# Two-layer network on one core: how the softplus rows of the recurrence reach all 128 partitions

**Trace summary.** One profiled execution on the slowest core, in us unless ns is written; L12 is line 12 of the kernel. 1 busy time (PEld: TensorE's weight loads), 2 busy tenths in 40 slices (PEclk: granted clock), 3 DMA queues, 4 the chain that ended last, 5 costly groups with the idle time before them and its releaser, 6 DMA issues. The chain is left out here.

```text
span 2992.4 us, 32223 instructions
## 1 busy us (share of the span) xinstructions
PE 2660.6 (89%) x9905; PEld 1219.1 (41%) x9906; DVE 1345.3 (45%) x2107; ACT 761.4 (25%) x1567; POOL 744.2 (25%) x789
## 2 busy tenths in 40 slices
PE   6779989989988697888988797979799899999987
PEld 2233443443444233433433343334344355555543
DVE  5738538539521355446534654465130122222237
ACT  1021231131121134423423352334100011111122
POOL 5416217227110211031003202210053022222245
PEclk7679989999989797989789889979899999999998
DMA  9000040040030200000010001000632156655446
GB/s 316 0 14 4 0 141 4 0 127 1 1 112 28 109 1 15 27 20 15 1 47 0 14 1 46 1 14 1 227 137 88 40 171 200 220 195 186 151 121 192
DMA packets 124357, 223.62 MB, mean 75 GB/s; under 512 B 10880, under 2 KB 63104, under 8 KB 124256
## 3 DMA queue, kind: packets, MB, share of 16 engines
q1 hardware_dynamic: 98656, 138.29, 14.1%
q0 software_dynamic: 25600, 83.91, 8.3%
HBM read 208.41 MB, written 88.08 MB: 99 GB/s over the span
## 5 line engine op out<-in xcount | busy, mean ns | idle before, releaser
L519 DVE TENSOR_TENSOR_SCAN h<-ps,u 128x512 f32<-128x512 f32 x256 | 302.9, 1213 | 56.5 <-POOL u L476 56.3
L476 POOL TENSOR_TENSOR u<-xpT,dbc 128x512 f32<-128x512 f32 x224 | 276.9, 1267 | 132.0 <-ACT dbc L430 131.3
L1973 PE MATMUL ps_expert<-w_gu,rowsT 128*128 x768 | 268.6, 494 | 4.9 <-DMA w_dn<-in_w_dn 4.9
L814 PE MATMUL ps<-w_qkv,x_inT 128*128 128x512 f32 x384 | 182.1, 632 | 52.7 <-PEq L1492 27.8
L1993 PE MATMUL ps_expert<-w_dn,hT_exp 96*128 x384 | 180.8, 593 | 0.6 <-DVE hT_exp L2032 0.6
L936 POOL TENSOR_TENSOR sq<-sq,r_rows 128x1024 f32<-128x1024 f32 x16 | 37.6, 2348 | 553.5 <-DVE r_rows L963 553.5
L1973 PEld LDWEIGHTS ps_expert<-w_gu,rowsT 128*128 128x128 f32 x768 | 139.7, 192 | 84.3 <-issue 7.8
L998 DVE TENSOR_TENSOR sq<-sq 128x1024 f32<-128x1024 f32 (+3 forms) x128 | 105.6, 835 | 137.0 <-POOL sq L945 137.0
L1250 DVE TENSOR_REDUCE nmx<-ps 128x2 f32<-128x256 f32 (+3 forms) x128 | 105.5, 824 | 114.6 <-PE ps L1085 113.4
L1180 ACT ACTIVATE pr<-ps,nmx 128x128 f32<-128x128 f32 (+3 forms) x256 | 120.7, 522 | 129.4 <-DVE nmx L1250 129.4
L2069 POOL DMA_DIRECT2D expert_out<-y_exp x96 | 52.3, 545 | 351.4 <-ACT y_exp L2047 345.0
(11 more groups left out here) (271 smaller groups left out, 4300.9 us busy)
## 6 DMA issues: line engine op xcount, KB each, us to landing
w_gu<-in_w_gu SPq DMA_DIRECT2D x96, 768.0 KB
w_dn<-in_w_dn SPq DMA_DIRECT2D x96, 384.0 KB
expert_rows<-zeros SPq DMA_DIRECT2D x4, 6144.0 KB, 25.8
rows<-expert_rows POOLq DMA_DIRECT2D x96, 256.0 KB, 3.1
expert_out<-y_exp POOLq DMA_DIRECT2D x96, 256.0 KB, 2.3
x_inT<-x3T SPq DMA_DIRECT2D x5, 1024.0 KB, 5.6
x_inT<-in_xT SPq DMA_DIRECT2D x4, 1024.0 KB, 5.8
x<-in_x SPq DMA_DIRECT2D x4, 1024.0 KB, 6.6
```

Of the source, the lines that this page charges most:

```text
L476: nc.gpsimd.tensor_tensor(A.u[:, i % RING, :], A.xpT[:, c, :], A.dbc[:, s % 2, :], ALU.mult).then_inc(sem["product"], 1)
L519: nc.vector.tensor_tensor_scan(A.h[:, i % HRING, :], decay_ps[:, c, s:s + 1].to_broadcast([P, S]), A.u[:, i % RING, :], 0.0, ALU.mult, ALU ...
L814: last = nc.tensor.matmul(st.ps[:, bank, :], st.xT_in[:, k, j * P:(j + 1) * P], st.w_qkv[:, k, n * E:(n + 1) * E], start=(k == 0), stop=(k ...
L1973: last = nc.tensor.matmul(ps[:, 2 + p, 0:2 * INNER], rowsT[:, p, k, :], w_gu[:, bass.ds(at, 1), k, :].rearrange("p a n -> p (a n)"), start ...
```

**Starting point.**

| | before |
|---|---|
| time, median of 3 runs | 2996.81 us (2986.12 to 2998.99) |
| the profiled execution's own time | 2993.94 us |
| its span in the trace, mean granted clock of TensorE | 2992.4 us, 0.903 |
| PE busy | 2660.6 us, 89% |
| DVE busy | 1345.3 us, 45% |
| ACT busy | 761.4 us, 25% |
| POOL busy | 744.2 us, 25% |
| DMA | 223.62 MB, mean 75 GB/s |

**Reference program.**

```python
def _L0_attn_ref(x, proj_in_w, proj_in_b, proj_out_w, proj_out_b, A, B_w, C_w, D_param):
    BATCH, SEQ, EMBED, STATE = (4, 512, 512, 16)
    x_proj = x @ proj_in_w.T + proj_in_b
    delta = jax.nn.softplus(x_proj @ B_w.T)          # one row of 512 tokens for each of 16 states
    sigA = jax.nn.sigmoid(A)
    def step(h, inp):
        x_t, d_t = inp
        h = h * sigA + x_t[:, :, None] * d_t[:, None, :]
        y_t = h.sum(axis=1) @ C_w.T + D_param * x_t
        return (h, y_t)
    ...
    return y @ proj_out_w.T + proj_out_b + x

x = _layernorm(x + _L0_attn_ref(...), axis=-1)        # recurrence
x = _layernorm(x + _L0_xattn_ref(...), axis=-1)       # attention over ctx_512
x = _layernorm(x + _L0_ffn_ref(...), axis=-1)         # two experts, both computed, one chosen per token
... # second layer: polynomial attention, softmax attention, 32 routed experts
```

**Modification.** The 16 rows of delta are stored to a DRAM tensor by SyncE; SyncE waits for that store, and then loads each row back with one DMA that writes it to all 128 partitions. Four buffers (`DRING`) hold the spread rows instead of two, each with a semaphore of its own; the load of state s waits until the products of state s-4 are done. The TensorE product and the ScalarE copy of each state go, and VectorE's own products read the row from SBUF instead of PSUM. The masked bias of the ffn has one buffer instead of two, so its ScalarE step waits for GpSimd's step before. The new code of SyncE stands in `mix_sync` behind the loads of the batch, so a later batch's loads, and what `weave` plans behind them, are issued after the rows of the batch before.

```diff
@@ -255,14 +255,15 @@
 
 
 MIX_COUNT = {"xT_loaded": 16, "x_loaded": 16, "ctx_loaded": 16, "doubled": NT, "x_biased": NT, "xp_psum": KC, "xp_ready": KC, "z_psum": 1,
-             "soft": 3, "delta_ready": 1, "decay_placed": 1, "kvT_psum": 1, "kvT_ready": 1, "kv_psum": 1, "kv_ready": 1,
-             "spread_psum": STATE, "spread_copied": STATE, "product": 0, "own_product": 0, "scanned": STATE * KC,
+             "soft": 3, "delta_ready": 1, "delta_stored": 16, "decay_placed": 1, "kvT_psum": 1, "kvT_ready": 1, "kv_psum": 1, "kv_ready": 1,
+             "product": 0, "own_product": 0, "scanned": STATE * KC,
              "summed": STATE, "sums_ready": 1, "y_psum": KC, "y_ready": KC, "out_psum": NT,
              "mix_psum": 1, "mix_ready": 1, "sim_psum": NT, "sim_stats": NT, "sim_var": NT, "sim_rstd": 2 * NT,
              "sim_gamma": NT, "sim_affine": NT, "sim_max": NT, "sim_exp": NT, "sim_recip": NT,
              "row_ready": 2 * NT, "stats_ready": 2 * NT, "var_ready": 2 * NT, "rstd_ready": 4 * NT, "x_ready": 2 * NT,
              "xt_psum": 2 * NT, "xt_ready": 2 * NT}
 HRING = 8
+DRING = 4
 Y_BANKS = (1, 2, 3, 0)
 
 
...
@@ -322,29 +323,7 @@
                                 start=False, stop=True, tile_position=(96, 0))
     last.then_inc(sem["kv_psum"], 1)
 
-    def spread(s):
-        if s == 0:
-            pe.wait_ge(sem["delta_ready"], nth("delta_ready", b, 1))
-        if s == 1:
-            pe.wait_ge(sem["kvT_ready"], nth("kvT_ready", b, 1))
-        if s >= 2:
-            pe.wait_ge(sem["spread_copied"], nth("spread_copied", b, s - 1))
-            by_dve = (s - 1) * KC - shared_out((s - 1) * KC)
-            pe.wait_ge(sem["own_product"], nth("own_product", b, by_dve))
-        nc.tensor.matmul(st.ps[:, 1 + s % 2, :], st.ident[0:STATE, s:s + 1].to_broadcast([STATE, P]), A.delta[:, :],
-                         start=True, stop=True).then_inc(sem["spread_psum"], 1)
-
-    yield base + M.spread(0)
-    spread(0)
-    yield base + M.spread(1)
-    spread(1)
     for s in range(STATE):
-        if s + 2 < STATE and s:
-            yield base + M.spread(s + 1)
-            spread(s + 1)
-        if s == STATE - 2:
-            yield base + M.spread(s + 1)
-            spread(s + 1)
         yield base + M.total(s)
         if s == 0:
             pe.wait_ge(sem["kv_ready"], nth("kv_ready", b, 1))
...
@@ -358,7 +337,7 @@
         yield base + M.y(c)
         if c == 0:
             pe.wait_ge(sem["sums_ready"], nth("sums_ready", b, 1))
-            pe.wait_ge(sem["spread_copied"], nth("spread_copied", b, STATE))
+            pe.wait_ge(sem["kvT_ready"], nth("kvT_ready", b, 1))
         nc.tensor.matmul(st.ps[:, Y_BANKS[c], :], st.w_c[:, c * P:(c + 1) * P], A.sums[:, :],
                          start=True, stop=True).then_inc(sem["y_psum"], 1)
     for k in range(KC):
...
@@ -422,12 +401,6 @@
     act.wait_ge(sem["kv_psum"], nth("kv_psum", b, 1))
     nc.scalar.activation(A.kv[:, :, :], st.ps[:, 3, :].rearrange("p (j c) -> p j c", j=NT), ACT.Copy
                          ).then_inc(sem["kv_ready"], 1)
-    for s in range(STATE):
-        yield base + M.spread(s) + 0.5
-        act.wait_ge(sem["spread_psum"], nth("spread_psum", b, s + 1))
-        if s >= 2:
-            act.wait_ge(sem["product"], nth("product", b, shared_out((s - 1) * KC)))
-        nc.scalar.activation(A.dbc[:, s % 2, :], st.ps[:, 1 + s % 2, :], ACT.Copy).then_inc(sem["spread_copied"], 1)
     for time in rstd_steps(nc, st, A.norm, sem, act, 2 * NT * b, lambda j: base + M.row(j)):
         yield time
     if b >= 2:
...
@@ -470,10 +443,10 @@
             if by_vector(i):
                 continue
             yield base + M.scan(i) - 1.4
-            pool.wait_ge(sem["spread_copied"], nth("spread_copied", b, s + 1))
+            pool.wait_ge(st.spread[s % DRING], 16 * (b * (STATE // DRING) + s // DRING + 1))
             if i >= RING:
                 pool.wait_ge(sem["scanned"], nth("scanned", b, i - RING + 1))
-            nc.gpsimd.tensor_tensor(A.u[:, i % RING, :], A.xpT[:, c, :], A.dbc[:, s % 2, :], ALU.mult
+            nc.gpsimd.tensor_tensor(A.u[:, i % RING, :], A.xpT[:, c, :], A.dbc[:, s % DRING, :], ALU.mult
                                     ).then_inc(sem["product"], 1)
 
 
...
@@ -499,10 +472,10 @@
 
     def own_product(i):
         s, c = i // KC, i % KC
-        dve.wait_ge(sem["spread_copied"], nth("spread_copied", b, s + 1))
+        dve.wait_ge(st.spread[s % DRING], 16 * (b * (STATE // DRING) + s // DRING + 1))
         if i >= RING:
             dve.wait_ge(sem["scanned"], nth("scanned", b, i - RING + 1))
-        nc.vector.tensor_tensor(A.u[:, i % RING, :], A.xpT[:, c, :], st.ps[:, 1 + s % 2, :], ALU.mult
+        nc.vector.tensor_tensor(A.u[:, i % RING, :], A.xpT[:, c, :], A.dbc[:, s % DRING, :], ALU.mult
                                 ).then_inc(sem["own_product"], 1)
 
     for i in range(STATE * KC):
...
@@ -582,6 +555,20 @@
         sp.wait_ge(st.loaded["rows_stored"], 32 * (b - 1))
     if b:
         sp.dma_start(st.x[b % 2][:, :, :], T["x"][b].rearrange("(j p) d -> p j d", p=P)).then_inc(sem["x_loaded"], 16)
+    yield base + MixPlan.delta + 0.1
+    sp.wait_ge(sem["delta_ready"], nth("delta_ready", b, 1))
+    sp.dma_start(T["delta_rows"][b], st.mixing.delta[:, :]).then_inc(sem["delta_stored"], 16)
+    sp.wait_ge(sem["delta_stored"], nth("delta_stored", b, 16))
+    for s in range(STATE):
+        if s < DRING:
+            yield base + MixPlan.delta + 0.2
+        else:
+            yield base + MixPlan.scan((s - DRING + 1) * KC - 1) + 0.1
+            by_pool = shared_out((s - DRING + 1) * KC)
+            sp.wait_ge(sem["product"], nth("product", b, by_pool))
+            sp.wait_ge(sem["own_product"], nth("own_product", b, (s - DRING + 1) * KC - by_pool))
+        sp.dma_start(st.mixing.dbc[:, s % DRING, :], T["delta_rows"][b][s].partition_broadcast(P)
+                     ).then_inc(st.spread[s % DRING], 16)
 
 
 
...
@@ -678,13 +665,13 @@
     XT, base, nth = st.xT[b % 2], PERIOD * (b + 1), ffn_nth
     F = st.ffn
     for j in range(NT):
-        yield base + 1.5 + 3.0 * j
+        yield base + 1.5 + 3.0 * j + 0.6 * (j > 0)
         if b == 0 and j == 0:
             act.wait_ge(st.made["bias_apart"], 1)
         act.wait_ge(sem["choice"], nth("choice", b, 1))
-        if j >= 2:
-            act.wait_ge(sem["biased"], nth("biased", b, 2 * (j - 1)))
-        nc.scalar.activation(F.masked[:, j % 2, :], st.bias_0b[:, :], ACT.Copy, scale=F.first[:, j:j + 1]
+        if j >= 1:
+            act.wait_ge(sem["biased"], nth("biased", b, 2 * j))
+        nc.scalar.activation(F.masked[:, :], st.bias_0b[:, :], ACT.Copy, scale=F.first[:, j:j + 1]
                              ).then_inc(sem["bias_masked"], 1)
     for e, func, bias in ((0, ACT.Relu, st.b_1a), (1, ACT.Gelu, st.b_0a)):
         for f in range(NF):
...
@@ -713,7 +700,7 @@
         nc.gpsimd.tensor_tensor(X[:, j, :], X[:, j, :], st.bias_1b[:, :], ALU.add).then_inc(sem["biased"], 1)
         pool.wait_ge(sem["biased"], nth("biased", b, 2 * j + 1))
         pool.wait_ge(sem["bias_masked"], nth("bias_masked", b, j + 1))
-        nc.gpsimd.tensor_tensor(X[:, j, :], X[:, j, :], F.masked[:, j % 2, :], ALU.add).then_inc(sem["biased"], 1)
+        nc.gpsimd.tensor_tensor(X[:, j, :], X[:, j, :], F.masked[:, :], ALU.add).then_inc(sem["biased"], 1)
 
 
 def ffn_vector(nc, st, sem, mixed, dve, b):
...
@@ -1326,6 +1313,9 @@
         st.made = signals(nc, ctx, "filled a_exp a_more decay bias_apart".split(), "made_")
         everything = [h for d in (mixed, experts, st.loaded, st.made) for h in d.values()]
         st.loads = dict.fromkeys(("first", "small", "out", "sim", "ffn"), 0)
+        spread = signals(nc, ctx, [f"spread_{n}" for n in range(DRING)])
+        everything += list(spread.values())
+        st.spread = list(spread.values())
         st.table = None
         A, F = Held(), Held()
         st.mixing, st.ffn = A, F
...
@@ -1344,7 +1334,7 @@
         st.w_b = held("w_b", [P, KC, STATE], weights(T["w_b"]), "small")
         st.w_k = held("w_k", [P, CTX], T["w_k"], "small")
         held("ident", [P, P], T["ident"], "small")
-        st.bias_rows = held("bias_rows", [P, E], T["bias_rows"], "small")
+        st.bias_rows = held("bias_rows", [P, CTX], T["bias_rows"], "small")
         st.ones_at = held("ones_at", [P, 64], T["ones_at"], "small")
         st.w_c = held("w_c", [P, E], T["w_c"], "small")
         st.b_k = held("b_k", [P, 1], T["b_k"], "small")
...
@@ -1370,7 +1360,7 @@
         st.xT = [sb(f"xT_{n}", [P, KC, S]) for n in range(2)]
         st.ctxT = sb("ctx_T", [P, S])
         A.xpT = sb("xpT", [P, KC, S])
-        A.dbc = sb("dbc", [P, 2, S])
+        A.dbc = sb("dbc", [P, DRING, S])
         A.h = sb("h", [P, HRING, S])
         A.u = sb("u", [P, RING, S])
         A.sums = A.mixT = sb("sums", [P, S])
...
@@ -1387,7 +1377,7 @@
         F.hT = sb("hT", [P, NF, S])
         F.scores = sb("scores", [P, 2 * NT])
```

(6 more changed lines are left out.)

**Effect.** The kernel now needs 0.97% less time.

| | before | after |
|---|---|---|
| time, median | 2998.99 us (7 runs, 2986.12 to 3005.55) | 2968.14 us (7 runs, 2961.54 to 2977.06) |
| ratio to before | | 0.9903, 95% interval 0.9879 to 0.9926 |
| span of the profiled execution | 2992.4 us | 2963.6 us |
| PE busy | 2660.6 us | 2571.5 us |
| ACT busy | 761.4 us | 723.8 us |

The change makes the kernel about 1% faster. 25.1 of the profiled 28.8 us are there when the first layer ends.

The account below looks back on a forecast made before the run. It took TensorE to set the pace of batches 1 to 3, then VectorE once spreading went. From 2997 us it took 10 for those batches and 2 for batch 0's recurrence, and added 14 for its late start: 2999 us, range 2980 to 3024.

Parts of the forecast that it names:

- the charge for a later first row in batches 1 to 3: Start of each recurrence: two DMAs at 2.3 us each replace product and copy of about 2.7 us, 2 to 3 us later.
- what the rounds of these batches give: Rounds of batches 1 to 3: each gives about 0.4 us once spreading goes, 6 to 7 us a batch.
- what the rounds of batch 0 give: Batch 0's recurrence, with no ffn beside it and already VectorE's: a small gain, 2 us.
- TensorE sets the pace of batches 1 to 3: Recurrences beside an ffn: TensorE busy throughout, a round every 5.68 us; without spreading, its remaining 4.65 us wait for scans.
- VectorE's limit is about 5.25 us a round: Rounds of batches 1 to 3: VectorE's share is 5.05 us, about 5.25 with small gaps.
- Batch 0 starts 12 to 16 us later: Batch 0's recurrence: store and broadcasts queue behind expert weights, 5 MB or 13 us left, nothing hiding it.
- The clock could fall in TensorE's new gaps: TensorE's idle gaps drop it to 1.2 GHz; a quarter of 48 rounds take 4 us more, ending near 3045 us.

**Why the prediction was wrong.**

The forecast was 2999 us, no change, inside 2980 to 3024 us. Measured were 2968.14 us against 2998.99, ratio 0.9903 (0.9879 to 0.9926).

**Main cause.** While an ffn ran beside the recurrence (batches 1 to 3), TensorE was busy without a gap and set the round (the work of one of the 16 states): 5.68 us, of which the product that spreads a row of delta took 1.05. Taking it out shortened those three recurrences by 10.5, 12.1 and 12.9 us from delta to sums, 35.5 in all. Two runs show that this is TensorE's time. With the products put back as dead work into the changed kernel, the rows still coming early by DMA, the three recurrences were back at 100.0, 103.4 and 103.3 us (before: 100.0, 103.3, 103.4) and the time at 2998.23 us, 30 more than the changed kernel's. (That this equals the kernel before, ratio 0.9999, interval 0.9983 to 1.0015, is in part luck: in the traces its first layer ends 9.0 us later, and its second layer is 7.7 us shorter.) And in the kernel before, the product cut to 64 of 512 columns, which leaves out the other tokens and makes it 0.7 us shorter, shortened the round by the same 0.7 us, to 4.98, and gave 89.3, 91.0 and 89.3 us (changed kernel: 89.5, 91.2 and 90.5), with the path through PSUM and ScalarE kept. The first of the two runs has the change's single bias buffer and its order of loads, the second has neither, so these do not set the length of the recurrences.

**What failed in the forecast.** Three terms of its sum were mis-sized: the charge for a later first row in batches 1 to 3 (6 to 9 us, measured a gain of 9.1), what the rounds of these batches give (about 20 us, measured 26.5), and what the rounds of batch 0 give (2 us, measured 8.4).

Point by point:

- *TensorE sets the pace of batches 1 to 3, and once relieved it waits for VectorE's scans.* Right. In batch 1 of the changed kernel VectorE is busy for 78.02 of 80 us and TensorE for 73.81.
- *VectorE's limit is about 5.25 us a round, a busy time of 5.05 with small gaps, so a round gives 0.4 us.* The mechanism was right, the size off. From the first sums of batch 1 (TensorE's adding up of the scans of one state) to its last, 15 rounds, it took 76.5 us (243.95 to 320.44) against 85.6 (240.31 to 325.86): 5.10 a round instead of 5.70, a gain of 0.6. The two stretches, before and after (length, then busy us of PE, PEld, DVE, ACT, POOL; granted clock, DMA share, GB/s):

```profile
240.31:325.86 85.55, 85.55 (x271) 28.21 (x270) 77.11 (x72) 15.14 (x23) 62.60 (x51) 1.00 0.00 1
```
```profile
243.95:320.44 76.49, 70.82 (x243) 24.38 (x243) 76.43 (x72) 6.09 (x8) 66.63 (x51) 1.00 0.20 58
```

  VectorE is idle for 0.06 us of 76.49, so the gaps, for which the forecast added 0.2 us a round, are not there. Its busy time a round hardly changed, 5.14 us before and 5.10 after: the 60 scans took 67.99 us instead of 70.70, since they no longer wait for GpSimd's products one by one, but its own 8 products took 7.32 us instead of 4.73 (last section). Batches 2 and 3 took 76.5 and 77.2 us for the same 15 rounds, against 85.6 each, so the three gained 26.5 us.
- *The first row comes 2 to 3 us later, since two DMAs replace a product and a copy that take 2.7 us.* Wrong in sign. The 2.7 us were batch 0's. In batches 1 to 3 the spreading product stood behind projection and ffn matmuls in TensorE's fixed order. From the start of delta's instruction to the first product on GpSimd it took 6.6, 8.3 and 8.4 us (227.0 to 233.64, 445.0 to 453.26, 663.2 to 671.57), and with store and load through DRAM 5.5, 7.2 and 5.8 us (232.1 to 237.61, 439.6 to 446.81, 650.0 to 655.83). To the first sums it took 13.3, 16.7 and 16.7 us before and 11.9, 13.6 and 12.2 after: a charge of 6 to 9 us for the three batches was a gain of 9.1. The early row alone did not give it. With the products kept as dead work the first product came just as early, 5.5, 5.5 and 5.6 us after delta's instruction, and the first sums still after 13.3, 16.7 and 16.7 us: TensorE's order held them.
- *Batch 0's recurrence gains 2 us in itself.* Too low. From first to last product it takes 76.7 us instead of 85.1, 8.4 less. Its rounds were not VectorE's, as the forecast had it (it was busy for 49.7 of 54.5 us in five pairs of rounds, and in the changed kernel for all of 48.9), but a loop: GpSimd waited 2.12 us in each pair of rounds for a row, and that row's product stood behind the sums on a TensorE at 1.2 GHz (granted clock 0.50). In the timeline of the kernel before, the sums, the product and the copy that GpSimd waits for:

```profile
95.97 1.94 PE L353 MATMUL ps<-h,ones_at 128*32 128x512 f32 x8 [1.90 <-DVE h L519]
...
97.84 2.07 PE L334 MATMUL ps<-delta,ident 16*128 16x512 f32 x2
99.95 0.60 ACT L430 ACTIVATE dbc<-ps 128x512 f32<-128x512 f32 x1 [5.25 <-PE ps L334]
100.62 2.49 POOL L476 TENSOR_TENSOR u<-xpT,dbc 128x512 f32<-128x512 f32 x2 [2.13 <-ACT dbc L430]
```

  Here the early rows do help: with the products kept as dead work batch 0's products still took 76.8 us. A cheaper product helps as well: with 64 columns they took 75.4 us (34.73 to 110.17).
- *Batch 0 starts 12 to 16 us later, behind the expert weights in SyncE's queue.* Right: the first product moved from 35.19 to 48.68 us, 13.5 later. With those weights issued behind the rows of the changed kernel it started at 37.70 us.
- *The clock could fall in TensorE's new gaps.* It did not: 1.00 in all three recurrences beside an ffn.

The sum went wrong by the recurrences: -35.5 us in batches 1 to 3 where -10 was forecast, +5.2 in batch 0 where about +12 was. With some +5 us of the other stretches, the first layer ends 25.1 us earlier. The remaining 3.7 us of the profiled difference lie in the second layer, whose code is the same. There stages of equal work differ from one trace to the next: a stage of the first batch in the second layer, between two DMA issues, took 121.6 us in the changed kernel (1110.32 to 1231.88 us) at a granted clock of 0.85, and 128.2 before (1137.44 to 1265.63) at 0.80. It took 121.6 at 0.85 also with the dead products, and 127.9 at 0.80 with the expert weights issued late. What sets the clock of that stage was not tried.

**What to carry to other kernels.**

When a change hands the pace to another engine, that engine's busy time a round is the limit; a further allowance for gaps needs a row that shows them. Here VectorE was busy for 5.14 us a round before and the round became 5.10, without gaps. Recorded times of a consumer that is fed one piece at a time show the pace of its feeder: the scans stood 1.23 us apart behind GpSimd's products, and 1.12 with products ready. A latency measured where an engine is idle doesn't hold where its order is full: behind other matmuls, a product and a copy took longer than a store, a wait and a load. And a small transfer that gates the work pays for all that was issued ahead of it in its queue, here 11 us of batch 0's start for 8.5 MB of weights. Loading them behind it took 14.2 us off the first layer in one trace; the medians of the whole time differ by 4.7 us, with intervals that overlap.

**What the runs showed of the hardware.**

**VectorE and GpSimd get in each other's way when both read two SBUF tiles.** The kernel after, batch 0, VectorE's own product (L478) beside GpSimd's (L449), and the durations of all of them:

```profile
83.40 9.24 POOL L449 TENSOR_TENSOR u<-xpT,dbc 128x512 f32<-128x512 f32 x7 [0.53 <-DVE h L492]
...
84.30 0.91 DVE L478 TENSOR_TENSOR u<-xpT,dbc 128x512 f32<-128x512 f32 x1
```
```profile
L449 POOL TENSOR_TENSOR u<-xpT,dbc x224: 1251/1266/1793, 48.7 to 734.2; 128x512 f32<-128x512 f32 x112
...
L478 DVE TENSOR_TENSOR u<-xpT,dbc x32: 664/916/1828, 54.8 to 733.9; 128x512 f32<-128x512 f32 x32
```

The same of the kernel before, where VectorE's product read its row in PSUM:

```profile
L476 POOL TENSOR_TENSOR u<-xpT,dbc x224: 1256/1266/1289, 35.2 to 760.5; 128x512 f32<-128x512 f32 x112
...
L505 DVE TENSOR_TENSOR u<-xpT,ps x32: 658/661/665, 41.3 to 758.5; 128x512 f32<-128x512 f32 x32
```

(Columns: minimum, median and maximum in ns.) With both operands in SBUF VectorE's product takes 0.92 us in the median instead of 0.66, and seven GpSimd products around it 9.24 us instead of 8.77. The product put in at 84.30 us starts while one of GpSimd's runs, and GpSimd's next then takes 1.72 us instead of 1.26. Two operands in SBUF alone are not slower: the shortest took 0.66 us. The kernel before with its spreading product cut to 64 columns, with the row in PSUM, has 657/659/662 and a GpSimd maximum of 1290. The Trainium skill, "SBUF — State Buffer", section "SBUF: two separate sides", states that the two engines share a port pair as an exclusive lock, also taken by a VectorE operation with two SBUF inputs against a GpSimd operation that reads SBUF, and that the one that comes second waits for the whole of the first. The traces agree: each of the two is held by part of the other's length, 0.26 and 0.46 us. By the medians this costs VectorE 8 x 0.26 = 2 us in each recurrence (2.6 in batch 1, 7.32 less 4.73), on the engine that is now the limit.

**A small transfer waits for the whole queue.** The 32 KB store of delta was through after 12.0 us with the weights ahead of it (33.32 to 45.35 us) and after 1.6 us without (32.88 to 34.48). The last 2 MB load ahead of it landed at 45.1 us, the store 0.2 us later. The Trainium skill, "DMA: Bandwidth & Descriptors", section "Queues, rings and completion order", states that each engine consumes a row's descriptors in ring order, and that SyncE owns one such row. The two runs agree. No run put the store into another queue while the weights were under way, so the order in the queue and the load of the DMA engines are not told apart by an experiment.
